# Orders of their own for the first and last tiles, and another place for the loading of two weights, in a fused state-space and mixture-of-experts kernel

## What was changed

- Each engine has three written orders: a head (tiles by number), the loop (unchanged) and a tail. The head stands in place of the bodies before the loop, the tail in place of those behind it.
- The loads of w1 and w2 are issued by ScalarE at the start, into two buffers: the old one and slots 4 to 7 of the ring `hb` of GpSimd's products. The first tile's products of those slots wait for both splits. SyncE issues w3's load behind the first tile's last B rows, no longer behind the small weights.
- ScalarE splits w1 after the first tile's second `wi` (before: after its second `zb`), and w2 after its softplus (before: after its tenth `decay1`). VectorE does both low parts after the first `c` (before: the second after the tenth `scan1`).
- VectorE negates the decay rates after its first norm statistics, before: ahead of them. ScalarE waits for them before its first decay, not before its first norm. GpSimd no longer waits for the small weights at the start.
- The bank `side` has one semaphore for each step that fills it, not one for all.

The core of the diff, with the orders cut to the first lines of the head:

```diff
+SP_HEAD = """
+0:load_x.0 0:b_out.0 0:bbc.0.1.2 0:load_cur.0 1:load_x.0 0:bbc.3 2:load_x.0 0:bbc.4.5.6.7 1:b_out.0
...
+ACT_HEAD = """
+0:xn.0 0:xT.0 0:wi.0.1 0:bt.0 0:zb.0.1 0:soft.0 1:xn.0 0:decay1.0.1 0:ud.0 0:decay0.0 0:decay1.2.3.4
...
+DVE_HEAD = """
+0:ln.0 1:ln.0 0:scan0.0 0:scan1.0 2:ln.0 0:scan0.1 0:scan1.1 0:c.0 0:scan0.2 0:scan1.2 0:sum.2 0:scan0.3 0:sum.3
+0:scan0.4 0:sum.4 0:scan1.3 0:sum.5 0:scan0.5 0:scan1.4 0:sum.6 0:scan0.6 0:scan1.5 0:scan0.7 0:sum.7 0:scan0.8
...
+POOL_HEAD = """
+0:rstd.0 1:rstd.0 0:delta.0 0:du.0 0:dbu.0.1.2.3.4.5.6.7.8.9.10.11.12.13.14.15 2:rstd.0 1:delta.0 1:du.0
...
+        def bodies(eng, engine, program):
+
+            head, body, tail = ORDER[engine]
+            program([((tile, 0), step, arg) for tile, step, arg in head], None)
             with eng.Fori(*LOOP) as j:
-                program(j, ALL)
-            for j in range(LOOP[1], LAST + 1):
-                program(j, body_parts(j))
+                program([((j, SHIFT[part]), step, arg) for part, step, arg in body], body)
+            program([((tile, 0), step, arg) for tile, step, arg in tail], body)
...
+        stage2 = hb[:, HB_RING // 2:, :, :].rearrange("p r n t -> p (r n t)")[:, 0:HIDDEN]
...
-                sp_eng.wait_ge(blank, 2)
-                sp_eng.dma_start(stage_in, w1_all.rearrange("p (g c) -> p g c", g=GROUPS)).then_inc(w1_in, 16)
...
-                        if isinstance(j, int) and j + SHIFT[part] == 0 and arg == 3:
-                            load_w2()
+                        if first(turn) and arg == NG - 1:
+                            load_w3()
...
             pool.memset(stage_pad, 0.0).then_inc(blank, 1)
+            pool.memset(stage2_pad, 0.0).then_inc(blank, 1)
             pool.memset(w3_sb[:, :, :], 0.0).then_inc(blank, 1)
-            pool.wait_ge(small_in, 16 * SMALL)
...
+                        if first(turn) and HB_RING // 2 <= arg < HB_RING:
+                            pool.wait_ge(w_lo, 2)
...
+                        if first(turn) and arg == 0:
+                            act.wait_ge(a_ready, 1)
...
-                    if isinstance(j, int) and j + SHIFT[part] == 0 and (step, arg) in (("zb", 1), ("decay1", 9)):
-                        cut_hi(step == "decay1")
+                    if first(turn) and (step, arg) in (("wi", 1), ("soft", 0)):
+                        cut_hi(step == "soft")
...
+            act.wait_ge(blank, 2)
+            for dst, src, landed in ((stage_in, w1_all, w1_in), (stage2_in, w2_all, w2_in)):
+                act.dma_start(dst, src.rearrange("p (g c) -> p g c", g=GROUPS)).then_inc(landed, 16)
             act.wait_ge(small_in, 16 * SMALL)
             act.activation(a_sb[:, :, :], a_sb[:, :, :], ACT.Exp).then_inc(a_exped, 1)
             act.wait_ge(consts, CONSTS)
             act.wait_ge(bank_blank, 1)
-            act.wait_ge(a_ready, 1)
-            bodies(act, program)
+            bodies(act, "act", program)
...
-                    if isinstance(j, int) and j + SHIFT[part] == 0 and (step, arg) in (("c", 0), ("scan1", 9)):
-                        cut_lo(step == "scan1")
+                    if first(turn) and step == "ln":
+                        dve.wait_ge(a_exped, 1)
+                        dve.tensor_scalar(a_sb[:, :, :], a_sb[:, :, :], -1.0, None, ALU.mult).then_inc(a_ready, 1)
+                    if first(turn) and step == "c":
+                        cut_lo(False)
+                        cut_lo(True)
```

More of the change, by code:

```diff
@@ L75 @@
+4:turn.5 2:w3.5 2:h2.7 2:h1.8 2:w3.6 2:h2.8 2:w3.7 2:h2.9
+"""
+PE_LOOP = """
 d:wi_res.0 b:h1.9 b:w3.8 d:turn.6 b:w3.9.10 b:h1.10 b:h2.10 d:wi_res.1 b:h1.11 b:w3.11 e:xT.0 b:h2.11 d:turn.7.8
@@ new lines @@
+0:decay0.1.2 0:first.0.1 0:ud.1 0:decay0.3 0:wi_res.0 0:decay0.4 0:decay1.5.6 0:decay0.5 0:decay1.7.8.9
+0:wi_res.1 0:decay0.6 1:xT.0 0:decay0.7.8.9.10 0:decay1.10.11.12 0:decay0.11 1:wi.0.1 0:decay0.12
+0:decay1.13.14.15 1:bt.0 0:decay0.13.14.15 1:zb.0.1 1:soft.0 1:decay0.0 1:decay1.0.1.2 2:xn.0 1:decay0.1
+1:decay1.3.4.5.6 1:decay0.2 1:decay1.7 1:decay0.3 1:decay1.8 1:decay0.4.5 1:first.0 1:decay0.6 1:first.1
+1:decay1.9.10.11 1:wi_res.0 1:decay0.7 1:wi_res.1 1:ud.0.1 1:decay1.12 2:xT.0 1:decay0.8.9.10.11 2:wi.0.1
@@ new lines @@
+0:silu.18 2:decay0.12 0:silu.19.20 2:decay0.13 3:bt.0 2:decay1.12.13 2:decay0.14 2:decay1.14.15 1:x1n.0
+2:decay0.15 3:zb.0 0:silu.21.22 3:zb.1 3:soft.0 1:x1T.0 1:xh.0 0:silu.23 0:weigh.0 1:silu.0.1 3:decay1.0.1
+3:decay0.0 3:decay1.2.3 3:decay0.1 1:silu.2.3 0:weigh.1 1:silu.4 3:decay0.2 3:decay1.4.5 3:first.0.1 3:decay0.3
+1:silu.5.6 3:decay1.6 3:decay0.4.5 1:gate_exp.0 1:silu.7.8.9 3:decay0.6 1:silu.10.11 3:wi_res.0
+3:decay1.7.8.9.10 3:decay0.7 3:decay1.11 1:silu.12 3:wi_res.1 1:silu.13 3:decay1.12 3:decay0.8 3:decay1.13
@@ L92 @@
 """
-DVE_ORDER = """
+ACT_TAIL = """
+13:decay0.11 14:wi.1 11:silu.18 13:decay1.14.15 13:decay0.12 11:silu.19.20 13:decay0.13 14:bt.0 13:decay0.14.15
+14:zb.0 11:silu.21 14:zb.1 11:silu.22 14:soft.0 12:x1T.0 12:xh.0 11:silu.23 11:weigh.0 12:silu.0 14:decay0.0
+14:decay1.0.1.2 14:decay0.1 12:silu.1.2.3.4 11:weigh.1 14:decay0.2 14:first.0.1 14:decay0.3 12:silu.5.6
+14:decay0.4 12:gate_exp.0 14:decay1.3.4 15:xn.0 14:decay0.5 14:decay1.5.6.7.8 12:silu.7.8 14:wi_res.0
+14:decay0.6 12:silu.9 14:wi_res.1 12:silu.10.11 15:xT.0 14:decay0.7 14:decay1.9 12:silu.12 14:ud.0 12:silu.13
@@ L106, with entries_of @@
 """
[L109 to L119, removed]
+POOL_TAIL = """
+13:dbu.8.9.10 15:rstd.0 12:rstd1.0 13:dbu.11.12.13.14.15 14:delta.0 14:du.0 14:dbu.0.1.2.3 11:gather.0.1
+14:dbu.4 13:ymul.0 14:dbu.5.6 12:gem.0 12:w.0 14:dbu.7.8.9.10.11 13:rstd1.0 14:dbu.12.13.14.15 15:delta.0
+15:du.0 15:dbu.0.1 12:gather.0 15:dbu.2.3 14:ymul.0 12:gather.1 15:dbu.4.5.6 13:gem.0 13:w.0
+15:dbu.7.8.9.10.11.12.13 14:rstd1.0 15:dbu.14.15 13:gather.0.1 15:ymul.0 15:rstd1.0 14:gem.0 14:w.0
+14:gather.0.1 15:gem.0 15:w.0 15:gather.0.1
+"""
+def entries_of(text):
+    entries = []
+    for entry in text.split():
+        at, step = entry.split(":")
+        step, *args = step.split(".")
+        entries += [(int(at) if at.isdigit() else at, step, int(arg)) for arg in args]
+    return entries
+ORDER = {"sp": [entries_of(text) for text in (SP_HEAD, SP_LOOP, SP_TAIL)],
+         "pe": [entries_of(text) for text in (PE_HEAD, PE_LOOP, PE_TAIL)],
+         "act": [entries_of(text) for text in (ACT_HEAD, ACT_LOOP, ACT_TAIL)],
+         "dve": [entries_of(text) for text in (DVE_HEAD, DVE_LOOP, DVE_TAIL)],
+         "pool": [entries_of(text) for text in (POOL_HEAD, POOL_LOOP, POOL_TAIL)]}
 def mamba_moe_kernel(nc, x, w_in, w_delta, b_delta, w_b, w_c, a_log, d_param, w_out, wg_t, bias, w1_all,
@@ L124, in mamba_moe_kernel @@
     NT = x.shape[0] * x.shape[1] // TOK
-    steps = orders()
-    SIDE = ("xT", "wi", "wi_res", "dz", "bt", "ct", "yT", "wo", "x1T", "gate")
+    SIDE = {"xT": 1, "wi": NH, "wi_res": NH, "dz": NH, "bt": 1, "ct": 1, "yT": NH, "wo": 1, "x1T": 1, "gate": 1}
     SHIFT = {"f": 1, "m": 0, "e": -1, "d": -2, "c": -3, "b": -4, "a": -5}
[L131 to L153, removed]
+    LOOP = (1 - min(SHIFT[part] for engine in ORDER for part, _, _ in ORDER[engine][1]), NT - 1)
     ctx = ExitStack()
@@ L249, in mamba_moe_kernel @@
         xnT_ready, wi_ready, sres_ready = sem("xnT_ready"), sem("wi_ready"), sem("sres_ready")
-        side_full = sem("side_full")
+        side_full = {step: sem(f"side_full_{step}") for step in SIDE}
         zb_ready, soft_steps, delta_ready, du_ready = (
@@ L291, in carry_waits, with first @@
             eng.nop(nofuse=True)
-        def bodies(eng, program):
-            for j in range(FIRST, LOOP[0]):
-                program(j, body_parts(j))
+        def bodies(eng, engine, program):
+            head, body, tail = ORDER[engine]
+            program([((tile, 0), step, arg) for tile, step, arg in head], None)
             with eng.Fori(*LOOP) as j:
-                program(j, ALL)
-            for j in range(LOOP[1], LAST + 1):
[L300 to L312, removed]
+                program([((j, SHIFT[part]), step, arg) for part, step, arg in body], body)
+            program([((tile, 0), step, arg) for tile, step, arg in tail], body)
+        def first(turn, tile=0):
+            return isinstance(turn[0], int) and turn[0] + turn[1] == tile
         def turned_before(grp):
@@ L344, in load_small, with program @@
                     sp_eng.dma_start(w3_by_group[lo - k * P:hi - k * P, :, n, :], w3_of[lo:hi, :, :]).then_inc(w3_in, 16)
[L346 to L355, removed]
+            def program(entries, before):
+                for turn, step, arg in entries:
                     at = TT * turn[0] + TT * turn[1]
@@ L360, in program @@
                         sp_eng.dma_start(x_in[:, :, :], x_t[:, bass.ds(at, TT), :]).then_inc(x_in_sem, 16)
-                        if isinstance(j, int) and j + SHIFT[part] == 0:
+                        if first(turn):
                             load_small()
@@ L477, in program, with read_side @@
```

(70 more changed lines are left out.)

223 lines of the change are left out of this document (181 added, 42 removed).

## The program it belongs to

```python
# layer 1: selective state space, on layernorm(x)
u, res = split(x @ W_in); u = silu(u)              # 256 channels each
delta = softplus(u @ W_delta + b_delta)
B, C = u @ W_B, u @ W_C                            # 16 states
A = -exp(A_log)                                    # the decay rates
h = exp(delta * A) * h + delta * B * u             # over 256 steps, for each channel and state
y = (h * C).sum(states) + u * D
x = x + (y * silu(res)) @ W_out
# layer 2: 8 experts, 4 chosen, and a shared one, on layernorm(x)
gate = x @ Wg + bias; weights = softmax over the 4 largest
x = x + shared(x) + sum_e weights[e] * (silu(x @ W1[e]) * (x @ W2[e])) @ W3[e]
```

## Baseline

| | before |
|---|---|
| median of three runs | 1600.95 us (1597.64 to 1606.98) |
| profiled execution, its own time | 1600.77 us |
| its span in the trace | 1598.9 us |
| TensorE busy | 1466.7 us (92%) |
| VectorE busy | 1443.5 us (90%) |
| ScalarE busy | 1210.7 us (76%) |
| GpSimd busy | 848.4 us (53%) |
| 220 to 1420 us: TensorE, VectorE busy | 1185.6, 1182.4 us of 1200 |
| 1460 to 1580 us: TensorE, VectorE busy | 120.0, 58.2 us of 120 |
| 1580 us to the end: TensorE, VectorE busy | 12.2, 3.0 us of 19 |
| mean granted clock of TensorE (1 is full) | 0.965 |

### Its profile

One profiled execution on the slowest core, in us unless ns is written; L12 is line 12 of the kernel. 1 busy time (PEld: TensorE's weight loads), 2 busy tenths in 40 slices (PEclk: granted clock), 3 DMA queues, 4 the chain that ended last, 5 costly groups with the idle time before them and its releaser, 6 DMA issues.

```text
span 1598.9 us, 30425 instructions
## 1 busy us (share of the span) xinstructions
PE 1466.7 (92%) x9216; PEld 1210.6 (76%) x9216; DVE 1443.5 (90%) x2884; ACT 1210.7 (76%) x1789; POOL 848.4 (53%) x509
## 2 busy tenths in 40 slices
PE   3255699999999999999999999999999999999998
PEld 1133378878888887878888887878888798878887
DVE  0789899999999999999999999999999999998443
ACT  3464678888888888888888888978888888884332
POOL 1848474665546374665646385655737484661000
PEclk9567799999999999999999999999999999999999
DMA  4312121201212121201212121111212121100000
GB/s 149 112 41 79 41 80 41 74 14 47 81 41 87 41 87 41 71 16 40 86 41 86 40 83 38 55 38 40 86 41 86 41 79 36 64 23 10 6 7 7
DMA packets 50458, 86.97 MB, mean 54 GB/s; under 512 B 4647, under 2 KB 32804, under 8 KB 50340
## 3 DMA queue, kind: packets, MB, share of 16 engines
q1 hardware_dynamic: 50340, 85.66, 16.2%
HBM read 80.93 MB, written 4.72 MB: 54 GB/s over the span
## 4 chain that ended last, share of the span: by engine, by line
PE 57%; issue 14%; POOL 9%; DVE 8%; ACT 7%; DMA 2%; SPq 1%; DVEq 0%; POOLq 0%; ACTq 0%
PE eo_bank L889 18%; PE turn L836 8%; PE h L873 8%; PE h L875 7%; PE h L874 7%; POOL hb L452 5%; DVE hb L650 4%; PE side L800 3%; ACT L511 2%; PE side L813 2%; PE side L806 2%; DMA bbc<-b_rows 2%; DVE acc L662 2%; POOL soft L445 1%; POOL delta L440 1%
## 5 line engine op out<-in xcount | busy, mean ns | idle before, releaser
L452 POOL TENSOR_TENSOR hb<-soft,bbc 128x1024 f32<-128x1024 f32 x256 | 619.6, 2441 | 250.0 <-PE turn L836 207.5
L889 PEld LDWEIGHTS eo_bank<-w_sb,gated 128*128 128x128 f32 x3840 | 467.5, 192 | 34.8 <-issue 16.0
L889 PE MATMUL eo_bank<-w_sb,gated 128*128 128x128 f32 x3840 | 488.4, 276 | 5.0 <-DVE o L738 3.1
L662 DVE SCALAR_TENSOR_TENSOR acc<-turn,c_sb,acc 128x256 f32<-128x256 f32 x960 | 404.8, 471 | 10.2 <-PE turn L836 8.6
L511 ACT ACT_TABLE_LOAD x297 | 381.1, 1283 | 5.2
L836 PE MATMUL turn<-ident,hb 128*128 128x128 f32 x2048 | 313.6, 282 | 69.5 <-DVE acc L662 37.7
L836 PEld LDWEIGHTS turn<-ident,hb 128*128 128x128 f32 x2048 | 251.4, 145 | 130.8 <-issue 54.7
L594 ACT ACTIVATE s<-h 128x512 f32<-128x512 f32 x384 | 221.7, 596 | 150.9 <-PE h L875 144.0
L650 DVE TENSOR_TENSOR_SCAN hb<-decay,hb 128x512 f32<-128x512 f32 x256 | 330.2, 1317 | 5.0 <-issue 5.0
L650 DVE TENSOR_TENSOR_SCAN hb<-decay_bank,hb 128x512 f32<-128x512 f32 x256 | 310.0, 1211 | 20.5 <-POOL hb L452 13.5
L726 DVE TENSOR_TENSOR gated<-h,s 128x512 f32<-128x512 f32 x384 | 254.8, 676 | 47.3 <-PE h L875 35.1
(11 more groups left out here) (86 smaller groups left out, 1408.4 us busy)
## 6 DMA issues: line engine op xcount, KB each, us to landing
bbc<-b_rows SPq DMA_DIRECT2D x128, 512.0 KB, 5.7
x_in<-x_dram SPq DMA_DIRECT2D x16, 256.0 KB, 3.0
x_cur<-x_dram SPq DMA_DIRECT2D x16, 256.0 KB, 3.3
out_dram<-o SPq DMA_DIRECT2D x16, 256.0 KB, 2.4
gated<-w_all_dram SPq DMA_DIRECT2D x2, 1534.5 KB, 7.3
w_sb<-w_all_dram SPq DMA_DIRECT2D x5, 192.0 KB
b_rows<-cbT SPq DMA_DIRECT2D x16, 32.0 KB, 1.6
w_in_sb<-w_in_dram SPq DMA_DIRECT2D x1, 256.0 KB, 3.2
```

Of the source, the lines that this page charges most:

```text
L452: pool.tensor_tensor(hb[:, arg % HB_RING, :, :], du[:, h, :].unsqueeze(1).broadcast_to((P, GN, TOK)), bbc[:, r, :].rearrange("p (n t) -> p ...
L662: dve.scalar_tensor_tensor(acc[:, blk, :], turn_bank[pair][:, i * DI:(i + 1) * DI], c_sb[:, blk, n:n + 1], acc[:, blk, :], ALU.mult, ALU.add)\
L889: mm = pe.matmul(eo_bank[:, blk * P:(blk + 1) * P], gated[:, k % GATED_RING, blk * P:(blk + 1) * P], w3_sb[:, pair, :], start=(n == 0), st ...
```

## Expected

The prediction took VectorE and TensorE to fill the loop, leaving gains only at the start, paced by VectorE's scans, and TensorE's end. Terms 2.7 + 1 + 8 + 2, about 14 us, gave 1587 us, range 1573 to 1599.

## On the chip

The edit saved 0.71% of the run time.

| | before | after |
|---|---|---|
| median of six runs | 1601.15 us (1597.64 to 1606.98) | 1590.7 us (1588.72 to 1592.9) |
| ratio | | 0.9929, 95% interval 0.9912 to 0.9946 |
| profiled execution: own time, span | 1600.77, 1598.9 us | 1588.72, 1586.9 us |
| TensorE, VectorE busy | 1466.7, 1443.5 us | 1469.3, 1434.7 us |
| 220 to 1420 us: TensorE, VectorE busy | 1185.6, 1182.4 us | 1187.2, 1180.9 us |

What follows compares the result with a forecast made beforehand.

Steps and rivals of the forecast that it cites:

- the loop can't change: Between 220 and 1420 us the unchanged order keeps VectorE busy 1182.4 and TensorE 1185.6 of 1200 us; nothing to win.
- the split of w1 leaves the chain, 2.7 us: Start, ScalarE: the 2.76 us split between step-size matmuls and softplus moves into a 3.77 us wait for TensorE; 2.7 us won.
- the first norm gains 1 us: Start: the norm no longer waits for negated rates, only for the last small weight; 1 us won of 3.39 waited.
- the rival: Start: early expert weights hold small ones back some 5 us, and the fifth product's wait eats the first tile's gain; 1604 us.
- 8 us from the reordering of the first tiles: VectorE, 60 to 220 us: 8 of 13.8 us idle taken back by reordering and ending GpSimd's wait for B rows.
- The wait for B rows behind the fetch of w2, 3.08 us: Start, GpSimd: w2's fetch stood ahead of later B rows; this 3.08 us wait ends, counted within the 8 us.
- the fifth product of GpSimd waits for both splits: Start: this wait replaces the one for B rows; VectorE's second split, 3.33 us, only moves.
- 2 us at the end: End: TensorE, alone with the experts left, idles 4.8 us between 1420 and 1460 us; 2 us won.

## Looking back

### Why the prediction was right, and where it wasn't

The forecast was 1587 us, between 1573 and 1599, faster with a chance of 0.73. The kernel took 1590.7 in place of 1601.15 us: faster by 10.5 us where 14 were forecast. The direction was right, and so was where the gain would come from: the order of the first tiles and the end. The sum holds one term of the wrong sign and two that were too small. That the total came near is partly luck: the first norm lost 5.3 us where 1 was to be won, and the first tiles and the end gave about 3 and 2 us more than their terms.

**The main cause: the written orders of head and tail.** With the new loading held fixed, going from the old orders to the new ones took the kernel from 1599.02 to 1590.7 us, 8.3 of the 10.5 us by the bare medians (9.6 if each is set against the runs of before that went with it). The new loading with the old orders took 1599.02 against 1599.92 before, which can't be told from nothing. The new orders with the old loading took 1594.05 us, 5.9 us less than before and 3.4 us more than with the new loading; there the second tile's input lay behind w3 in SyncE's queue and the first scan came at 53.8 us, against 51.9 in the changed kernel. So the trace shows how the new loading helps the new orders. That both together earn more than the sum of the two alone (10.5 against 5.9 and 0.9 us) is not shown: the intervals, 2 to 3 us to each side of every one of these numbers, leave it open.

**Step: the loop can't change (right).** VectorE was busy 1180.9 and TensorE 1187.2 of the 1200 us between 220 and 1420 us, as before. What is won or lost ahead of the loop is passed on: the first scan of the third tile came 6.7 us earlier, that of the fourteenth 8.1.

**Step: the split of w1 leaves the chain, 2.7 us (right).** The copy now runs while ScalarE waits for TensorE. The norm came 5.3 us later than before and softplus only 2.65 us later (41.86 against 39.20 us); the 2.6 us between are that term.

**Step: the first norm gains 1 us (wrong, it lost 5.3).** The prediction saw that ScalarE still waits for the last small weight and that 3 MB now travel beside it, but took the net as a gain of 1 us; it named small weights held back by some 5 us only as the way to the other side, and that half of the rival came true, with more than it said. Measured: the norm at 17.36 us in place of 12.09, the last small tensor landed at about 17.2 in place of 8.5, 8.7 us later. Moving only the issue of the two large weights to SyncE, behind the small ones, put the norm at 8.52 us and the kernel at 1581.95 us. So the early issue costs 8.75 us by the bare medians (7.5 against the runs of before, 6.5 in the two profiled executions), and with the wait for the decay rates gone and nothing in the way the norm starts 3.6 us earlier than before (8.52 against 12.09). By the Trainium skill, "DMA: Bandwidth & Descriptors", section "Queues, rings and completion order", each DMA engine takes turns between the queues that hold work for it, a packet at a time. The traces fit this, though they don't show the turns themselves: 4 KB tensors on SyncE's queue took 6.6 and 8.4 us to land beside the large ones on ScalarE's, and 2.6 and 2.0 us without them.

**Step: 8 us from the reordering of the first tiles (right in kind, too small).** From the first scan of tile 0 to that of tile 2 the kernel before took 159.8 us, the one after 149.0: 10.8 us, and 8.9 of them with the loading held fixed (157.9 us with the old orders). The prediction looked for them in VectorE's idle time alone; that gave 4.9 us. The other half, 5.1 us, came from scans that got shorter, which no idle time shows; most of the rest is the low part of w1, 4.6 us in place of 5.3. The wait for B rows behind the fetch of w2, 3.08 us, is gone as forecast, but it is gone with the old orders too. Against this stands a cost that the prediction didn't see. The new orders put the second tile's norm factor ahead of `delta` (the step sizes of the first tile) on GpSimd, and the fetch of its input behind the first tile's first B rows on SyncE. The input landed at 41.6 us, where with the same loading and the old orders it landed at 21.4; between softplus and `delta` lie 1.6 us, before 0.1, and with the large weights issued late 3.1. What issuing that input earlier would give, no run shows.

**Step: the fifth product of GpSimd waits for both splits (a wait; no run gives its price).** GpSimd stood 6.65 us there. In that time VectorE was doing the splits themselves and not idle, and the second, 3.34 us, was gone from among the later scans. No run left the wait out.

**Step: 2 us at the end (4 measured).** With the old tail put back alone the kernel took 1594.66 in place of 1590.7 us, and TensorE's idle time between 1420 and 1460 us went back from 0.6 to 4.6 us. From the first scan of the fourteenth tile to the end, the traces with a new tail take 393.3 to 394.3 us, those with the old one 397.1 to 399.1. The prediction took back 2 of the 4.8 us idle; nearly all of it could be had, since TensorE had the experts of over two tiles left to do, and its work there sets the end.

Together in the two profiled executions: +5.3 (norm), -2.65 (split), +1.5 (order on GpSimd) make the +4.1 of the first scan; then -10.8, and about -5 in loop and tail, give -12.0; the medians differ by 10.5. What stays open: how the 1.4 us between the third tile's scan and the fourteenth's came about. They are less than the loop itself differs from one execution to the next: with the old tail the same head and loop came to the fourteenth tile at 1200.5 us, not 1192.8, in its profiled execution.

### What to carry to other kernels

A head and a tail that are the loop with steps left out leave time lying where the loop's bound doesn't hold; here their own orders were worth 8.3 us of 1600, about half of it at the end, where one engine alone sets the pace. A large fetch that is needed later should not be issued beside small ones that everything waits for, and a queue of its own didn't protect them here: the same fetch issued 4.5 us later, behind them on their own queue (6.22 against 1.71 us), gave 6.5 to 8.75 us, depending on how it is counted. When steps are moved in one engine's order, look where the transfers that feed them stand in SyncE's. And a part of a change that shows no gain by itself may be what lets another part run, so try each alone before dropping one.

### What the runs showed of the hardware

**Scans stretch under GpSimd's products, if both inputs lie in SBUF.** The two kinds of scans have the same shape and differ in where the decay lies, PSUM (`decay_bank`) or SBUF (`decay`). For the whole kernel after, by the source line (ns min/median/max):

```profile
L807 DVE TENSOR_TENSOR_SCAN hb<-decay_bank,hb x256: 1190/1215/1231, 51.9 to 1450.8; 128x512 f32<-128x512 f32 x128
L807 DVE TENSOR_TENSOR_SCAN hb<-decay,hb x256: 1191/1215/3064, 53.1 to 1455.2; 128x512 f32<-128x512 f32 x128
```

None of the first kind took over 1.231 us. Of the second, 21 of 256 took over 1.4 us before and 16 after. All of them started while GpSimd had a product or sum of two tensors under way, and ended in the median 1.08 us after the end of that instruction: nearly a full scan later, as if they had begun when it ended. By the Trainium skill, "SBUF — State Buffer", section "SBUF: two separate sides", a VectorE instruction with two SBUF inputs and a GpSimd instruction that reads SBUF exclude one another from a shared port pair for their whole length, and whichever starts first has it. The traces agree. Before, 37 of these scans began during a product `hb`, after 34. In all but one the end is, to about 0.01 us, 1.21 us after the scan's own start or 1.08 us after the product's end, whichever is later; those that look unstretched had begun in the last 0.2 us of a product. The one left began together with its product at 57.30 us and went first: it took 1.20 us, and the product 3.35 in place of 2.34. Of the scans with their decay in PSUM 119 and 116 began during a product `hb`, and none was stretched.

The orders moved the scans relative to the products. What the SBUF scans took beyond 1.215 us each, between the first scans of the first and the third tile, comes to 10.9 to 12.5 us in the three traces with the old head and 5.4 to 6.0 in the four with the new one; that is the 5.1 us.

**Busy time hides a wait.** Such a scan counts as busy for its whole length. VectorE's busy time fell by 8.8 us (1443.5 to 1434.7) though it does the same 2884 instructions; 8.7 of them are in the 256 SBUF scans (337.1 to 328.4 us).

**Issues slow down too.** With the large weights under way SyncE needed 2.94 us to issue the 4 KB `wg_sb` (0.47 before, and 0.47 with the large ones issued behind), so the last small tensor was issued at 10.57 us in place of 5.75: of its 8.7 us delay 4.8 were the issue and 3.9 the landing.

**Matmuls of the start run at one of two paces, and the granted clock doesn't tell which.** The first step-size matmuls of the first tile (`dz`) took 3.75 us in one execution and 1.96 us in another, at the same place behind the same work of TensorE: with the large weights issued behind the small ones it started them at 22.12 us with the new orders and at 22.16 with the old, and ScalarE could go on at 24.11 us with the first, at 25.95 with the second. In the seven traces they took 3.7 us four times and 1.96 three times, under old orders and new ones alike. The granted clock is recorded as 1.00 (2.4 GHz) in both between 22 and 24 us. The two times lie apart by a factor of 1.9, near that between the clock's two levels (1.2 and 2.4 GHz), but the record doesn't show a change, and what halves the pace stays open. It moves a chain at the start by 1.8 us from one execution to the next.
